# A graph-attention layer on eight cores: passes that start on tiles still in SBUF, no multiplications on GpSimd, x in eight buffers

### Which function is being tuned?

```
h = relu(layernorm(x))                        # x: 4096 x 1024
seq = (h @ W_seq).reshape(N, 16, 64)
score1, score2 = seq . a1, seq . a2           # per node and head
scores = leaky_relu(score1[:, :, None] + score2[:, None, :], 0.2)
scores = scores + (1 - adj)[None] * -65500.0
hidden = softmax(scores) @ seq                # 16 heads, over 4096 nodes
out = x + elu(hidden.reshape(N, 1024) @ W_out + b_out)
```

### What was edited?

The order of tiles in a pass is rotated, so that a pass begins with the last three tiles of the pass before, which stay in their buffers; they are neither loaded nor stored anew. Tile turns alternate between `xT` and half of `acc`. x has eight buffers instead of three. The scales of the norm are made for two tiles at a time from tile 5 on, and the norm of a tile two ahead is issued before the high part of the next one. The multiplication by a2 moves from GpSimd to VectorE, two tiles at a time, and a1 and a2 are spread over the partitions by a matmul instead of by a DMA. The adjacency is laid out by chunk, has four buffers of its own, and 15 of its 16 chunks are turned into bytes before the maximum over partitions. Loads of weights for later passes are issued at other steps.

```diff
-X_SLOTS = 3
+X_SLOTS = 8
-ADJ_SLOTS = 3
+ADJ_SLOTS = 4
-ADJ_EARLY = 12
+STEP = T - HT_SLOTS
+def turned_at(q):
+    return STEP * (q // T) + q % T
+def tile_at(q):
+    return turned_at(q) % T
+def place(c, t):
+    return (t + HT_SLOTS * c) % T
+def seen(c, b):
+    return c * T + max(place(c, t) for t in range(BLK * b, BLK * (b + 1))) + 1
+def last_use(v):
+    return v + HT_SLOTS * min(NP - 1, v // STEP)
+SPREAD = {0: (2, 3), 1: (4,), 2: (5, 6), 3: (7,), 4: (8, 9)} | {q: (q + 5,) for q in range(5, T - 5)}
+SCALES = [(t,) for t in range(5)] + [tuple(range(t, min(t + 2, T))) for t in range(5, T, 2)]
...
-        known = c * T + BLK * (b + 1)
+        known = seen(c, b)
...
-ADJ_AT = tuple(4 + 2 * n for n in range(ADJ_EARLY)) + tuple(range(T - 3, T + 1))
+ADJ_AT = tuple(2 + 29 * n // 15 for n in range(ADJ_CHUNKS))
-W_AT |= {T + 4 + 2 * k: (2, k) for k in range(K)}
+W_AT |= {T + 10 + 2 * k: (2, k) for k in range(K)}
...
+        xTs = (xT[:, 0:2, :], acc[:, 2:4, :])
...
-                    if q is not None and T <= q + 2 < Q:
-                        load_hT(q + 2)
+                    for v in range(T, STEP * (NP - 1) + T):
+                        if last_use(v - HT_SLOTS) + 1 == n:
+                            load_hT(v)
...
-                    if n in (1, T, 2 * T):
-                        load_w_later(1 + n // T)
-                    if n == 3 * T:
-                        load_w_out(0)
-                        load_w_out(1)
+                    if n in (1, T + 6, 2 * T - 4):
+                        load_w_later(1 + (1, T + 6, 2 * T - 4).index(n))
+                    if n in (2 * T + 24, 2 * T + 27):
+                        load_w_out((n - 2 * T - 24) // 3)
+                    if n == 3 * T + 4:
...
-                def take_b0(t):
-                    pool.wait_ge(y0_taken, t + 1)
...
-                    pool.tensor_tensor(b_prod[:, t % 2], seq_x[:, :, t, 0:DH], a12[:, 1:2, :].to_broadcast([P, CH[0], DH]), ALU.mult
-                                       ).then_inc(b_prod_made, 1)
...
                 top_of_all(0)
-                for n in range(ADJ_EARLY, ADJ_CHUNKS):
-                    make_adj(n)
+                make_adj(ADJ_CHUNKS - 1)
...
-                    if t:
-                        pe.wait_ge(lo_made, 2 * (t - 1) + n + 1)
+                    if t >= 2:
+                        pe.wait_ge(lo_made, 2 * (t - 2) + n + 1)
...
-                        i = pe.transpose(xT[:, n, k * P:(k + 1) * P], xn[t % XN_SLOTS][:, c * P:(c + 1) * P], ident[:])
+                        i = pe.transpose(xTs[t % 2][:, n, k * P:(k + 1) * P], xn[t % XN_SLOTS][:, c * P:(c + 1) * P], ident[:])
...
+                            pe.matmul(acc[:, 0, 0:2 * DH], ones_f, a_rows, start=True, stop=True).then_inc(a_spread, 1)
...
                     if q is not None and q < T:
+                        for i in ROOTS.get((q, "ahead"), ()):
+                            root(i)
+                        if 0 < q and q + 2 < T:
+                            norm(q + 2)
                         if q + 1 < T:
                             for p in range(2):
                                 take_hi(q + 1, p)
-                        if q == 0:
-                            root(2)
-                        if q + 2 < T:
-                            norm(q + 2)
-                        take_y0(q)
-                        if q + 3 < T:
-                            root(q + 3)
...
+                    if q is not None and q < T:
+                        take_y0(q)
...
+                def take_b0(i):
+                    ts = slice(2 * i, 2 * i + 2)
+                    dve.wait_ge(y0_taken, 2 * i + 2)
+                    if i:
+                        dve.wait_ge(b0_taken, i)
+                    dve.tensor_tensor(b_prod, seq_x[:, :, ts, 0:DH],
+                                      a12[:, 1:2, :].unsqueeze(2).to_broadcast([P, CH[0], 2, DH]), ALU.mult).then_inc(b_prod_made, 1)
+                    dve.wait_ge(b_prod_made, i + 1)
+                    dve.tensor_reduce(bs[:, 0:CH[0], ts], b_prod, AX_X, ALU.add).then_inc(b0_taken, 1)
...
-            "adj": np.ascontiguousarray(own_adj.reshape(OWN, T, P).transpose(2, 1, 0)),
+            "adj": np.ascontiguousarray(own_adj.reshape(OWN, ADJ_CHUNKS, ADJ_CHUNK, P).transpose(1, 3, 2, 0)
+                                        .reshape(ADJ_CHUNKS, P, ADJ_CHUNK * OWN)),
```

More of the change, by code:

```diff
@@ L61, with slot, stored, loaded @@
 HT_SLOTS, HT_SLOTS_0 = 3, 5
-X_SLOTS = 3
+X_SLOTS = 8
 XN_SLOTS = 2
 ADJ_CHUNK = 2
-ADJ_SLOTS = 3
+ADJ_SLOTS = 4
 ADJ_CHUNKS = T // ADJ_CHUNK
-ADJ_EARLY = 12
 A_FROM = 4
+STEP = T - HT_SLOTS
[9 more added lines that the diff above has]
+    return v + HT_SLOTS * min(NP - 1, v // STEP)
+def slot(v):
+    return (v - STEP) % (HT_SLOTS_0 if v < T else HT_SLOTS)
+def stored(t):
+    return 16 * sum(slot(p) == slot(t) for p in range(t + 1))
+def loaded(v):
+    return 16 * sum(slot(p) == slot(v) for p in range(T, v + 1))
+def last_in(place):
+    return max(t for t in range(T) if slot(t) == place)
+SPREAD = {0: (2, 3), 1: (4,), 2: (5, 6), 3: (7,), 4: (8, 9)} | {q: (q + 5,) for q in range(5, T - 5)}
+SCALES = [(t,) for t in range(5)] + [tuple(range(t, min(t + 2, T))) for t in range(5, T, 2)]
+SCALE_OF = {t: i for i, group in enumerate(SCALES) for t in group}
+AT_ONCE = 7
+SPREAD_IN = {t: q for q, tiles in SPREAD.items() for t in tiles}
+ROOTS, SCALED_LATER = {}, {}
+for i in range(2, len(SCALES)):
+    q = SPREAD_IN[SCALES[i][-1]]
+    ROOTS.setdefault((q, "behind") if i < AT_ONCE else (q + 1, "ahead"), []).append(i)
+    if i >= AT_ONCE:
+        SCALED_LATER[q + 1] = i
+def scale_slot(t):
+    return (t + 1) % 4
+def scale_slots(i):
+    return slice(scale_slot(SCALES[i][0]), scale_slot(SCALES[i][0]) + len(SCALES[i]))
 PIECES = [(t, 0, D) for t in range(IT - 1)] + [(IT - 1, c, c + BANK) for c in range(0, D, BANK)]
@@ L212, in build_program @@
         stats = sb("stats", [P, 2, 6])
[L213 to L217, removed]
+        mv = sb("mv", [P, 4, 2])
+        var = sb("var", [P, 4])
+        std = sb("std", [P, 4])
+        scale = sb("scale", [P, 4])
+        shift = sb("shift", [P, 4])
         den_parts = sb("den_parts", [P, 2 * IT, 2])
@@ L222, in build_program @@
         seqs = (seq_x, seq_y)
+        x_in = seq_y[:].rearrange("p h t d -> p (h t d)")[:, 0:X_SLOTS * D].rearrange("p (s d) -> p s d", s=X_SLOTS)
+        acc_f = acc_sb[:].rearrange("p s h t m d -> p (s h t m d)")
+        xn = (acc_f[:, 0:D], acc_f[:, D:2 * D])
         hidT_f = hidT[:].rearrange("p k x i -> p (k x i)").bitcast(F32)
[L225 to L230, removed]
+        adj_stage = hidT_f[:, 0:ADJ_SLOTS * ADJ_CHUNK * OWN].rearrange("p (s i) -> p s i", s=ADJ_SLOTS)
+        b_prod = ex[:].rearrange("p m h t -> p (m h t)")[:, 0:2 * BCOL[0]].rearrange("p (h t d) -> p h t d", h=CH[0], t=2)
+        lo_f = lo_part[:].rearrange("p a b m d -> p (a b m d)")
+        a_rows, ones_f = lo_f[0:1, 0:2 * DH], lo_f[0:1, 2 * DH:2 * DH + P]
         w_stage = vals_f[:, 0:K * BCOL[0]].rearrange("p (k d) -> p k d", k=K)
@@ L335, in store_hT, with load_hT @@
                     sp.dma_start(hT_d[t], hTs[slot(t)].rearrange("p x k n -> p (x k n)")).then_inc(hT_stored[slot(t)], 16)
-                def load_hT(q):
-                    t = q % T
-                    if q < 2 * T:
+                def load_hT(v):
+                    t, old = v % T, v - HT_SLOTS
+                    if v < 2 * T:
                         sp.wait_ge(hT_stored[slot(t)], stored(t))
[L341 to L345, removed]
-                    else:
[L347 to L350, removed]
+                    sp.wait_ge(y_done, last_use(old) + 1)
+                    if old < T:
+                        sp.wait_ge(hT_stored[slot(old)], stored(old))
+                    else:
+                        sp.wait_ge(hT_loaded[slot(old)], loaded(old))
+                    sp.dma_start(hT[:, slot(v)].rearrange("p x k n -> p (x k n)"), hT_d[t]).then_inc(hT_loaded[slot(v)], 16)
                 def load_adj(n):
[L353 to L366, removed]
+                    if n >= ADJ_SLOTS:
+                        sp.wait_ge(adj_made, n - ADJ_SLOTS + 1)
+                    sp.dma_start(adj_stage[:, n % ADJ_SLOTS], adj[n]).then_inc(adj_loaded[n % ADJ_SLOTS], 16)
                 def load_arow(h):
@@ L407, in _ @@
                 load_w(1)
-                load_x(1)
                 for n, a in enumerate((a1, a2)):
-                    sp.dma_start(a12[:, n, :], a.partition_broadcast(P)).then_inc(a12_loaded, 16)
-                for t in range(2, 5):
+                    sp.dma_start(a_rows[:, n * DH:(n + 1) * DH], a.rearrange("(o d) -> o d", o=1)).then_inc(a_loaded, 16)
+                for t in range(1, 7):
                     load_x(t)
@@ L455, in _ @@
                 pool.partition_all_reduce(top_all[:], top[:], P, RMAX).then_inc(warmed, 1)
-                for s in seqs:
-                    pool.memset(s[:, :, :, DH:DC], 1.0).then_inc(ones_made, 1)
```

(143 more changed lines are left out.)

63 lines of the change are left out of this document (27 added, 36 removed).

### What did one profiled run look like?

The page is one execution under the profiler, slowest core; times in us unless marked ns, Lnnn a source line. Parts: engine busy times, 40 slices in busy tenths (PEclk is TensorE's granted clock), DMA queues, the critical chain, the costliest instruction groups (busy, mean ns, idle before and its releaser), DMA issues.

```text
span 727.8 us, 18846 instructions; the slowest of 8 cores (718.9 to 727.8 us)
## 1 busy us (share of the span) xinstructions
PE 674.4 (93%) x7682; PEld 585.5 (80%) x7682; DVE 545.6 (75%) x1127; ACT 522.2 (72%) x921; POOL 75.2 (10%) x61
## 2 busy tenths in 40 slices
PE   2999978986799999999999999997999999998997
PEld 2667756664689999999999999997999999688752
DVE  5889788873898897664888776538798695788825
ACT  4556667683789888882897778618988886599714
POOL 0134353451510000000000000000000000000000
PEclk9999999999899999999999999998999999999999
DMA  7799797979433243332633333436465555000002
GB/s 195 227 297 283 243 317 256 258 242 295 141 99 121 88 131 103 102 119 88 214 111 114 130 100 119 131 118 216 148 222 171 150 186 190 16 2 2 1 1 117
DMA packets 31224, 110.37 MB, mean 152 GB/s; under 512 B 3729, under 2 KB 3729, under 8 KB 30882
## 3 DMA queue, kind: packets, MB, share of 16 engines
q1 hardware_dynamic: 31138, 109.17, 47.6%
HBM read 90.25 MB, written 18.91 MB: 150 GB/s over the span
## 4 chain that ended last, share of the span: by engine, by line
PE 45%; issue 25%; DVE 13%; ACT 9%; DMA 6%; SPq 1%; POOL 0%; POOLq 0%; ACTq 0%; DVEq 0%
PE acc L581 19%; PE yb L507 7%; PE yb L509 7%; PE yb L508 7%; DMA hidT<-x 6%; ACT m L701 4%; DVE stats L826 3%; DVE prod L969 1%; DVE hT L850 1%; ACT vals L719 1%; PE acc L564 1%; DVE vals L977 1%; PE acc L566 1%; PE acc L565 1%; DMA a_by_head<-aT 1%
## 5 line engine op out<-in xcount | busy, mean ns | idle before, releaser
L701 ACT ACTIVATE m<-arow,bs 128x512 int8<-128x512 f32 x512 | 321.0, 707 | 3.4 <-PE acc L581 3.3
L581 PE MATMUL acc<-vals,m 128*128 128x130 f16 x4096 | 250.8, 220 | 3.7 <-DVE vals L977 3.6
L581 PEld LDWEIGHTS acc<-vals,m 128*128 128x128 fp8e4 x4096 | 244.6, 97 | 6.4 <-DVE vals L977 4.4
L507 PE MATMUL yb<-wy,hT 128*128 128x260 f16 (+1 forms) x512 | 136.3, 266 | 14.7 <-DMA hT<-hT_by_tile 9.1
L509 PE MATMUL yb<-wy,hT 128*128 128x260 f16 (+1 forms) x512 | 135.7, 265 | 0.0
L508 PE MATMUL yb<-wy,hT 128*128 128x260 f16 (+1 forms) x512 | 135.6, 265 | 0.0
L507 PE MATMUL yb<-wx,hT 128*128 128x260 f16 (+1 forms) x400 | 113.2, 283 | 0.0
L509 PE MATMUL yb<-wx,hT 128*128 128x260 f16 (+1 forms) x400 | 113.2, 283 | 0.0
L508 PE MATMUL yb<-wx,hT 128*128 128x260 f16 (+1 forms) x400 | 113.2, 283 | 0.0
L719 ACT ACTIVATE vals<-prod 128x520 f16<-128x520 f32 x128 | 75.2, 638 | 45.4 <-PE acc L581 29.8
L977 DVE SCALAR_TENSOR_TENSOR vals<-vals,prod 128x520 f16<-128x520 f16 x128 | 84.3, 700 | 10.9 <-ACT vals L719 10.9
(11 more groups left out here) (135 smaller groups left out, 869.7 us busy)
## 6 DMA issues: line engine op xcount, KB each, us to landing
hT<-hT_by_tile SPq DMA_DIRECT2D x96, 512.0 KB, 3.8
hidT<-x SPq DMA_DIRECT2D x32, 512.0 KB, 7.2
hT_by_tile<-hT SPq DMA_DIRECT2D x18, 512.0 KB, 8.8
vals<-adj SPq DMA_DIRECT2D x12, 512.0 KB, 8.7
arow<-a_by_head SPq DMA_DIRECT2D x16, 256.0 KB, 4.7
wst<-w_out SPq DMA_DIRECT2D x8, 512.0 KB, 5.3
hT_by_tile<-prod SPq DMA_DIRECT2D x7, 512.0 KB, 8.5
hT_by_tile<-hid SPq DMA_DIRECT2D x7, 512.0 KB, 8.8
```

What stands on the lines that cost most here:

```text
L507: pe.matmul(y, left[:, 0, k, :], hi[:, k, c0:c1], start=k == 0, stop=False)
L581: i = pe.matmul(acc[:, it, m * 2 * DC:(m + 1) * 2 * DC], mask[:, j, it * P:(it + 1) * P], vals[:, u % V_SLOTS, j, m].rearrange("p x d -> p ...
L701: i = act.activation(m1[:, u % M1_SLOTS, j, :].bitcast(I8), arow[:, h % AROW_SLOTS, :], ACT.Sign, bias=bs[:, h, b * BLK + j:b * BLK + j + 1])
```

### What were the times without the change?

| | before |
|---|---|
| median of 3 runs | 728.19 us (727.01 to 728.37) |
| the profiled execution's own time | 729.71 us |
| its span, slowest core (core 6) | 727.8 us (others from 718.9) |
| TensorE busy | 674.4 us, 93% |
| VectorE busy | 545.6 us, 75% |
| ScalarE busy | 522.2 us, 72% |
| GpSimd busy | 75.2 us, 10% |
| granted TensorE clock, mean of the span | 0.987 |
| DMA queue q1 | 109.17 MB, 47.6% of 16 engines |

### What was predicted before the run?

The prediction took TensorE to bound the kernel, at about 4.1 us a tile in the first pass. Its sum was 728 - 9 - 2 - 7 = 710 us, with 701 to 720 us in 8 of 10 cases.

### What happened to the run time?

Run time stayed within half a per cent, up by 0.46%.

The changed kernel takes 731.66 us (median of 5 runs) against 728.19 us before: a ratio of 1.0046, 95% interval 1.0029 to 1.0064. It is slower by half a per cent. The profiled execution took 731.16 us with a span of 729.0 us; the cores' spans lie between 726.0 and 729.0 us, where before they lay between 718.9 and 727.8 us. (One run of 783.79 us, with one die at a lower clock, is left out of the ratio.) GpSimd still turns the adjacency chunks into bytes, by a multiplication with a constant; it is only the multiplication by a2 that has left it.

The account below looks back on a forecast made before the run.

Parts of the forecast that it names:

- 9 us in the first pass: First pass: x buffers, earlier norm and alternating turns remove TensorE's waits, nearly all on the norm; 9 us of 13.2 gained.
- 2 us at the join of the first and second pass: Between first and second pass: one adjacency chunk instead of four behind the maximum over partitions relieves VectorE, 2 us gained.
- 7 us at the fourth pass: Fourth pass's start: resident tiles and earlier w_out loads take TensorE's 4.4 us hT wait and 3.6 us clock loss; 7 of 8.0.
- VectorE takes over GpSimd's multiplication: First pass: VectorE, busy 18.44 us of 20, gets this work; with denser DMA it limits the gain to 9 of 13.2 us.
- The way to the other side: Slow case: VectorE limits the first pass, DMA makes up nothing, rotated tiles delay comparisons into the tail; 732 us; slower 0.04.
- the stall stays: Before the maximum over partitions, between first and second pass: GpSimd's 12.5 us idle time was expected to remain.

### Why was the prediction wrong?

**What was forecast.** The kernel was to fall from 728 to 710 us: 9 us in the first pass, 2 us at the join of the first and second pass, 7 us at the fourth pass. It rose to 731.66 us.

**The main cause.** On ScalarE the norm two tiles ahead is issued before the high part of the next tile. With that order alone put back the changed kernel takes 719.46 us instead of 731.66, and the kernel before with only that order added takes 773.01 us instead of about 729. The prediction had counted this very order among the things that take TensorE's waits away. It read TensorE's 13.2 us of waits for the norm as a call for an earlier norm, and did not ask who else waits on ScalarE. ScalarE works in the order of issue; in every second tile it first waits for VectorE's variance (3.41 us in the trace), then takes the root, and the norm's 1.1 us stood between that and the high part. VectorE waited 1.88 us at that place, 0.76 us with the norm behind. VectorE's next variance, on which ScalarE waits again, follows that wait, so the 1.1 us are paid in every pair. What the order wins, an earlier norm, was worth nothing: TensorE's wait for the norm was replaced by a wait for the low part of the same tile (13.7, 4.8 and 4.2 us by the places of that tile).

From the tenth tile on the change also moved the root of each pair ahead of the high part; in the kernel before it was the last thing of a step. It is the root that waits for the variance, so the norm and the high part both stand behind that wait. What it costs wasn't tried: with the norm behind, VectorE still waits 15.1 us for the high part up to 169 us.

**VectorE takes over GpSimd's multiplication: named, but charged too little.** The prediction kept 4.2 us of the 13.2 back for this and for the denser DMA together. Leaving the multiplication out took 10.7 us off the changed kernel, and 7.7 us off the one with the norm behind (719.46 to 711.78), for 16 instructions of 0.8 us. The prediction had read VectorE's 18.44 us of 20 in one window of the kernel before, the densest of the pass (15.0 to 17.4 us of 20 from 80 to 160 us). In the changed kernel it is busy only 15.8 us of 20 (100 to 120 us), and the multiplication costs its length all the same, since it stands in the chain from one wait to the next. Where in that chain counts too: with the multiplication back on GpSimd and VectorE's sum moved behind the variance, where it fills the wait, the last projection of the first pass is copied at 166.5 us, against 171.8 us with the multiplication left out (medians of the cores).

**The way to the other side: the right number by luck.** The prediction gave 732 us for the case that VectorE becomes the limit, DMA makes up nothing and the rotated order of tiles delays the tail; 731.66 us came. Of its steps, VectorE's added work cost what was said. But the order on ScalarE, the larger cost, and the gain at the maximum are not in it, and in the tail the distance between the two kernels stays as it was (1.3 us at the fourth pass's last step, 1.2 us at the end).

**The start: put at nothing, and it was not nothing.** The third tile's projection is copied at 38.6 us instead of 32.0 on the slowest cores, 5.8 us later as a median of all. Putting back the order of the first two tiles brought 1.9 us of that (0.7 as a median) and nothing at the end (731.73 us). The rest stands in every variant of the changed kernel. With the norm behind, the pass is 4.5 us late at its third tile and 2.7 us late at its last, and with the multiplication left out besides, the last one comes 5.9 us earlier than before though the part behind the third tile is 10.0 us shorter. So the 9 us forecast for the waits could be had with the two costs gone, and the late start takes back some 4 us of them. Its cause stays open.

**The join of the first and second pass: the stall stays, but it is shorter and hidden in part, which was missed.** GpSimd's stall ahead of the maximum over partitions did stay, 7.7 us after 12.5. But it seems to begin when GpSimd's last other instruction ends, whether the data are there or not. Before, that instruction was the last multiplication, directly ahead of the maximum; in the changed kernel it is an adjacency chunk that ended at 179.0 us, 5.5 us before VectorE's own maximum was there, so VectorE waited 2.6 us instead of 12.0. From the last projection to the difference it is 5.2 us instead of 14.2: 9.1 us gained where 2 were forecast, 4.8 of them by the shorter stall and 4.2 by its earlier begin. TensorE's own wait behind the maximum fell from 5.1 to 2.7 us. With the multiplication back on GpSimd, where it is again the last instruction ahead of the maximum, the same stretch is 9.5 us. The Trainium skill, "GPSIMD Engine Reference", section "Instruction dispatch", tells of a load of code of about 6 us at the first call of a freshly loaded kernel, which no instruction of the profile shows; the stalls here, 6.4, 7.7 and 12.5 us between an elementwise instruction and the reduction, are of that length or longer. They are not at the first call, as the same reduction had run once at 0.96 us, and that code is loaded in them wasn't shown by a run.

**The fourth pass: the wait went, the time did not.** TensorE's wait for hT by DMA (4.4 us on the core read; 1.7 to 3.5 us on the others) was forecast to go, and it went; the granted clock over those 60 us rose from 0.94 to 0.97. But behind it stood VectorE, whose copies of the projection come behind its products: 3.1 us of new wait, 2.5 of them at once near 517 us. Of 7 us forecast 1.8 came.

**The sum as it came out,** in the profiled slowest cores: +6.6 us at the third tile and +6.3 us from there to the end of the first pass, -9.1 at the maximum, -0.8 up to the end of the third pass, -1.8 in the fourth, which leaves +1.2 us, and that is still the difference at the end. The medians of the runs differ by 3.5 us, as the profiled execution of the kernel before took 729.71 us, 1.5 us more than its median. The loss differs by core; on core 2, the fastest before (718.9 us), it is larger: its last projection of the pass is at 181.5 us instead of 164.1, and it ends at 726.2 us.

### What carries over to other kernels?

Where two engines wait for each other once per tile, look at what stands on the in-order queue between one's wait and what the other waits for; moving independent work ahead there costs its full length, even if it is what a third engine is seen to wait for. Work put onto an engine of such a pair is to be charged at nearly its full duration even if its busy share leaves room (10.7 of 13 us at 15.8 us busy of 20), unless it stands where the engine waits anyway. Compare two kernels tile by tile before a slower pass is explained: a part of the loss may lie in its first tiles. Where an engine stalls before a certain kind of instruction, give it its last other work earlier, so that the stall runs while the data are still being made.

### What did the runs show of the hardware that wasn't expected?

GpSimd's stall ahead of the first reduction over partitions after elementwise work took 6.4, 7.7 and 12.5 us, and the first elementwise instruction behind that reduction stalled 7.0 to 8.4 us again. The long stalls came with the DMA share at 1.00 while they lasted (12.5 us in the kernel before, 12.0 us in that kernel with the norm ahead), the short ones with 0.53 (7.7 us) and 0.51 (6.4 us); that the load on DMA makes the difference wasn't tried. The traces agree with a stall that counts from the end of the last other instruction: with the norm behind the high part in the changed kernel, the reduction began 7.1 us after that end, just as the data came, and VectorE waited 0.72 us:

```profile
167.15 2.77 POOL L506 TENSOR_SCALAR adjT<-hidT 128x1024 uint8<-128x1024 f32 x1 [1.36 <-DMA hidT<-adj]
177.03 0.39 POOL L513 PARTITION_ALL_REDUCE top_all<-top  x1 [7.10 <-DVE top L977]
```

A small VectorE instruction can also be stretched while GpSimd works. VectorE's shift and variance of the norm take 0.15 to 0.17 us as a rule and up to 1.02 us. From 24 to 176 us of the kernel before, the changed one and the one with the norm behind, 18 of these small instructions took over 0.3 us, and each of them overlapped a GpSimd instruction; 60 others overlapped one too and took 0.24 us or less. One such case in the kernel with the norm behind began together with a GpSimd chunk of 2.77 us at 103.33 us:

```profile
103.47 0.91 DVE L894 SCALAR_TENSOR_TENSOR shift<-mv,scale 128x2 f32<-128x2 f32 x1
```
